# Routed experts on one core: 32 instead of 16 full tiles, five instead of four shared items in the expert loop, and scales placed behind the next addition

### What does this kernel compute?

```python
logits = flat @ router_w.T + router_bias            # 2048 tokens x 32 experts
topk_scores, topk_idx = top_k(softmax(logits), 4)   # 8192 (token, expert) pairs
topk_scores = topk_scores / topk_scores.sum(-1)
h = silu(einsum('nd,ehd->neh', flat, gate_w)) * einsum('nd,ehd->neh', flat, up_w)
expert_out = einsum('neh,edh->ned', h, down_w)
out = (expert_out[chosen] * topk_scores).sum(1)
out = out + silu(flat @ sgate_w.T) * (flat @ sup_w.T) @ sdown_w.T   # shared experts
x = layernorm(x + out)
```

### What does the change do?

32 blocks are full tiles instead of 16, and 48 are halves instead of 64. The added 16 are found when the last batch is counted (`find_more`), ahead of the loop. The search for the halves (`find_rest`) moves from ahead of the loop to its round g = 2, and the copy that makes the second table ready (`keep_rest`) with its matmuls (`rest_spread`) from g = 1 to g = 4. A fifth shared item is done in the loop, so three remain behind it. The reciprocal and shift of each batch (`last_scale`) stand behind the next batch's addition, and ScalarE's steps are exchanged to match.

```diff
-FULL_GROUPS = FULL_BLOCKS // 2
-REST_BLOCKS = BLOCKS - FULL_BLOCKS
+FULL_GROUPS = FULL_BLOCKS
+REST_BLOCKS = BLOCKS - 2 * FULL_BLOCKS
...
-            return EARLY_ITEMS + n if rest == 0 and 0 <= n < SHARED else None
+            return EARLY_ITEMS + n if rest == 0 and 0 <= n < LATE_ITEMS - EARLY_ITEMS else None
-        LATE_ITEMS = EARLY_ITEMS + SHARED
+        LATE_ITEMS = EARLY_ITEMS + SHARED + 1
...
 # SyncE
-            for n in range(FULL_BLOCKS // 8):
+            for n in range(2 * FULL_BLOCKS // 8):
+                tier, at = divmod(8 * n, FULL_BLOCKS)
+                if tier == 1 and at == 0:
+                    sp.wait_ge(t_ready, 2)
+                    sp.wait_ge(scattered, 16 * TILES * TOP_K * BATCH)
...
-            sp.wait_ge(t_ready, 2)
-            sp.wait_ge(scattered, 16 * TILES * TOP_K * BATCH)
...
 # TensorE
+                if at == 1:
+                    nc.tensor.matmul(psum[:, MISC_1, 2 * EXPERTS:4 * EXPERTS], full_of_e, expert_tri, start=True, stop=True)
...
-                if g == 1:
+                if g == 4:
                     rest_spread()
...
-            late_up(LATE_ITEMS + 3)
...
-            late_down(LATE_ITEMS + 3)
...
 # ScalarE
             for b in range(BATCH):
-                norm_std(2, b)
                 if b > 0:
                     last_norm(b - 1, TILES * (b - 1))
+                norm_std(2, b)
...
 # VectorE
+            def find_more():
+
+                dve.wait_ge(t_summed, 2)
+                full_sums = psum[:, MISC_1, 2 * EXPERTS:4 * EXPERTS].rearrange("p (n e) -> p n e", n=2)
+                chain(nc.vector.tensor_tensor(more, full_sums, full_before[:], ALU.subtract))
+                chain(nc.vector.tensor_scalar(more_before, more, float(FULL_BLOCKS), None, ALU.min))
+                chain(nc.vector.tensor_tensor(rest_base[:], more_before[:, 1, :], more_before[:, 0, :], ALU.subtract))
+                chain(nc.vector.scalar_tensor_tensor(rest_base[:], rest_base[:], float(P), more_base, ALU.mult, ALU.add))
+                chain(nc.vector.tensor_tensor(more_before, more_before, full_before[:], ALU.add))
+                chain(pick_full(more, more_base, more_diag))
...
                 if k == 6:
-                    find_rest()
+                    find_more()
...
-                if g == 1:
+                if g == 2:
+                    find_rest()
+                if g == 4:
                     keep_rest()
...
             for b in range(BATCH):
                 add_chosen(b)
+                if b > 0:
+                    last_scale(b - 1)
                 norm_stats(2, b)
-                last_scale(b)
+            last_scale(LAST_B)
```

More of the change, by code:

```diff
@@ L162, in layer_program @@
         full_diag = table_bufs[:, 8 * BLOCKS:8 * BLOCKS + 2 * FULL_BLOCKS].rearrange("p (c n) -> p c n", c=2)
-        full_int = sb("full_int", [1, 2, FULL_BLOCKS], I32)
+        more_diag = table_bufs[:, 8 * BLOCKS + 2 * FULL_BLOCKS:8 * BLOCKS + 4 * FULL_BLOCKS].rearrange("p (c n) -> p c n", c=2)
+        full_int = sb("full_int", [1, 2, 2, FULL_BLOCKS], I32)
+        full_of_e = qk_swap[0:EXPERTS, 0, 0, 0:P]
+        MORE = 8 * BLOCKS + 4 * FULL_BLOCKS
+        more, more_before = (table_bufs[:, MORE + 2 * EXPERTS * n:MORE + 2 * EXPERTS * (n + 1)]
+                             .rearrange("p (n e) -> p n e", n=2) for n in range(2))
+        more_base = table_bufs[:, MORE + 4 * EXPERTS:MORE + 5 * EXPERTS]
         started = sb("started", [P, 2, EXPERTS])
@@ L398, in _ @@
             sp.wait_ge(scattered, 16 * TILES * TOP_K * LAST_B)
-            for n in range(FULL_BLOCKS // 8):
+            for n in range(2 * FULL_BLOCKS // 8):
[3 more added lines that the diff above has]
+                    sp.wait_ge(scattered, 16 * TILES * TOP_K * BATCH)
                 _, starts = nc.values_load_multi_w_load_instructions(
-                    full_int[0:1, 1, 8 * n:8 * n + 8], engines=[mybir.EngineType.SP], min_val=0,
+                    full_int[0:1, tier, 1, at:at + 8], engines=[mybir.EngineType.SP], min_val=0,
                     max_val=EXPERTS * REGION - P, skip_runtime_bounds_check_because=IN_RANGE)
@@ L659, in rest_spread @@
                                      table_diag[:, 2, a, :], start=True, stop=True)
+                nc.tensor.matmul(psum[:, MISC_1, 5 * REST_BLOCKS:5 * REST_BLOCKS + 2 * FULL_BLOCKS], all_ones,
+                                 more_diag.rearrange("p c n -> p (c n)"), start=True, stop=True)
                 nc.tensor.matmul(psum[:, MISC_1, 0:4 * REST_BLOCKS], all_ones,
@@ L821, in mid_down @@
                 n = k % SHARED
-                if n == 0:
+                if k == EARLY_ITEMS:
                     pe.wait_ge(t_ready, 2)
+                if k == LAST_B * SHARED:
+                    pe.wait_ge(s_added, LAST_B)
                 for i in range(TILES):
                     mm = nc.tensor.matmul(psum[:, MID_Y, i * P:(i + 1) * P], hidden_s[:, k % 2, i * P:(i + 1) * P],
-                                          shared_sb[:, n, 2, :], start=(n == 0 and i == 0), stop=(n == SHARED - 1),
+                                          shared_sb[:, n, 2, :], start=(n == 0 and i == 0), stop=(k == LAST_B * SHARED - 1),
                                           skip_group_check=True)
@@ L831, in _ @@
                 if 0 <= g < FULL_GROUPS and g % 4 == 0:
+                    tier, at = divmod(2 * g, FULL_BLOCKS)
+                    if tier == 1 and at == 0:
+                        pe.wait_ge(t_ready, 2)
                     _, loaded = nc.values_load_multi_w_load_instructions(
-                        full_int[0:1, 0, 2 * g:2 * g + 8], engines=[mybir.EngineType.PE], min_val=0,
+                        full_int[0:1, tier, 0, at:at + 8], engines=[mybir.EngineType.PE], min_val=0,
                         max_val=EXPERTS - 1, skip_runtime_bounds_check_because=IN_RANGE)
@@ L859, in late_up @@
                     pe.wait_ge(s_hidden, k - 1)
-                nc.tensor.matmul(psum[:, LATE_GATE[k % 2], :], shared_sb[:, n, 0, :], xT[:, LAST_B, :], start=True, stop=True)\
+                nc.tensor.matmul(psum[:, LATE_GATE[(k - LATE_ITEMS) % 2], :], shared_sb[:, n, 0, :], xT[:, LAST_B, :], start=True, stop=True)\
                     .then_inc(s_gated, 1)
-                nc.tensor.matmul(psum[:, LATE_UP[k % 2], :], shared_sb[:, n, 1, :], xT[:, LAST_B, :], start=True, stop=True)\
+                nc.tensor.matmul(psum[:, LATE_UP[(k - LATE_ITEMS) % 2], :], shared_sb[:, n, 1, :], xT[:, LAST_B, :], start=True, stop=True)\
                     .then_inc(s_upped, 1)
@@ L867, in late_down @@
                 pe.wait_ge(s_hidden, k + 1)
-                n = k % SHARED
-                if n == 0:
-                    pe.wait_ge(s_added, BATCH - 1)
                 for i in range(TILES):
                     mm = nc.tensor.matmul(psum[:, LATE_Y, i * P:(i + 1) * P], hidden_s[:, k % 2, i * P:(i + 1) * P],
-                                          shared_sb[:, n, 2, :], start=(n == 0 and i == 0), stop=False, skip_group_check=True)
+                                          shared_sb[:, k % SHARED, 2, :], start=False, stop=False, skip_group_check=True)
                 mm.then_inc(s_downed, 1)
@@ L1065, in late_silu @@
                 positive(act, s_hidden, k - 1)
-                nc.scalar.activation(silu_s[:, k % 2, :], psum[:, LATE_GATE[k % 2], :], ACT.Silu).then_inc(s_silu, 1)
+                nc.scalar.activation(silu_s[:, k % 2, :], psum[:, LATE_GATE[(k - LATE_ITEMS) % 2], :], ACT.Silu).then_inc(s_silu, 1)
             def e_take(q):
@@ L1384, in count_tiles, with pick_full @@
                 chain(nc.vector.tensor_scalar(tiles_int[:], tiles_int[:], 6, None, ALU.arith_shift_right))
-                nc.vector.tensor_copy(tiles_of_e[:], tiles_int[:]).then_inc(t_counted, 1)
+                chain(nc.vector.tensor_copy(tiles_of_e[:], tiles_int[:]))
+                chain(nc.vector.tensor_copy(tiles_int[:], psum[0:EXPERTS, MISC_1, 0:P]))
+                chain(nc.vector.tensor_scalar(tiles_int[:], tiles_int[:], 7, None, ALU.arith_shift_right))
+                nc.vector.tensor_copy(full_of_e, tiles_int[:]).then_inc(t_counted, 1)
             add_to = table_add.rearrange("p (c a) -> p c a", c=3)
-            def find_full():
-                dve.wait_ge(t_summed, 1)
-                sums = psum[:, FULL_SUM, 0:2 * EXPERTS].rearrange("p (n e) -> p n e", n=2)
+            def pick_full(sums, base, diag):
                 nc.vector.tensor_scalar(below[:, :, 0, :], sums, row_no, None, ALU.is_le)
-                nc.vector.tensor_scalar(full_before[:], sums, float(FULL_BLOCKS), 2.0, ALU.min, ALU.mult)
-                nc.vector.tensor_copy(choice[:, 0, :], expert_no)
-                chain(nc.vector.scalar_tensor_tensor(choice[:, 1, :], sums[:, 0, :], -float(P), region_of, ALU.mult, ALU.add))
+                chain(nc.vector.scalar_tensor_tensor(choice[:, 1, :], sums[:, 0, :], -float(P), base, ALU.mult, ALU.add))
```

(33 more changed lines are left out.)

### What does the profiler show before the change?

One profiled execution on the slowest core, in us unless ns is written; L12 is line 12 of the kernel. 1 busy time (PEld: TensorE's weight loads), 2 busy tenths in 40 slices (PEclk: granted clock), 3 DMA queues, 4 the chain that ended last, 5 costly groups with the idle time before them and its releaser, 6 DMA issues.

```text
span 704.7 us, 13653 instructions
## 1 busy us (share of the span) xinstructions
PE 636.8 (90%) x4182; PEld 379.5 (54%) x4182; DVE 512.4 (73%) x1307; ACT 404.0 (57%) x989; POOL 470.0 (67%) x447
## 2 busy tenths in 40 slices
PE   4699999999999998999999999999997898876794
PEld 2355555555555555555555555565554675554451
DVE  6867787777877997787788878779878544554425
ACT  2556656566755655667565666656544256665623
POOL 6177776766666565578888689887273776666652
PEclk9999999999999999999999999999999999999998
DMA  6265445664444544641111221111039233333335
GB/s 231 88 209 174 158 154 164 210 209 164 150 150 153 183 136 149 209 144 43 43 44 48 63 50 47 44 43 43 7 101 366 78 98 95 96 96 93 81 139 193
DMA packets 56006, 87.14 MB, mean 124 GB/s; under 512 B 10240, under 2 KB 25856, under 8 KB 54784
## 3 DMA queue, kind: packets, MB, share of 16 engines
q1 hardware_dynamic: 30736, 37.77, 19.4%
q10 hardware_dynamic: 20592, 38.54, 14.9%
q0 software_dynamic: 4608, 9.97, 4.0%
HBM read 21.76 MB, written 48.76 MB: 100 GB/s over the span
## 4 chain that ended last, share of the span: by engine, by line
PE 58%; DVE 14%; SPq 12%; issue 7%; ACT 5%; POOL 2%; DMA 1%; DVEq 0%; ACTq 0%; POOLq 0%
PE psum L478 14%; PE psum L493 14%; PE psum L464 12%; SPq L421 10%; PE psum L596 4%; DVE neg_max L1227 3%; DVE x_tok L1253 3%; ACT arena L972 2%; POOL rows L1768 2%; PE psum L516 2%; PE psum L512 2%; PE psum L513 2%; SPq L414 1%; DVE probsT L1235 1%; DVE normed_tok L1155 1%
## 5 line engine op out<-in xcount | busy, mean ns | idle before, releaser
L972 ACT ACTIVATE arena<-psum,neg_max 128x512 f32<-128x512 f32 x256 | 173.7, 684 | 181.4 <-DVE neg_max L1227 181.4
L1227 DVE TENSOR_REDUCE neg_max<-psum 128x1 f32<-128x512 f32 x256 | 164.6, 685 | 87.1 <-PE psum L464 86.1
L478 PE MATMUL psum<-ident,arena 128*128 128x128 f32 x1024 | 140.6, 281 | 2.2 <-ACT probsT L991 1.9
L493 PE MATMUL psum<-probsT,arena 128*64 128x512 f32 x512 | 138.1, 618 | 0.0
L478 PEld LDWEIGHTS psum<-ident,arena 128*128 128x128 f32 x1024 | 110.3, 141 | 49.6 <-issue 39.6
L1818 POOL DMA_INDIRECT choices<-headT,y_idx x80 | 78.4, 979 | 36.9 <-issue 18.9
L1726 POOL TENSOR_TENSOR qk_flat<-qk_flat,rope_sb 128x512 f32<-128x512 f32 x30 | 38.4, 1280 | 82.2 <-DMA qk_swap<-qk_flat 82.2
L1235 DVE COPY probsT<-psum 128x512 f32<-128x512 f32 x128 | 87.0, 680 | 2.7 <-PE psum L478 2.7
L1740 POOL TENSOR_TENSOR qk_lo<-qk_flat,qk_hi 128x512 fp32r<-128x512 f32 x60 | 77.4, 1291 | 4.7
L991 ACT ACTIVATE probsT<-psum 128x512 f32<-128x512 f32 x128 | 76.2, 595 | 5.1 <-PE psum L478 5.1
L1253 DVE SCALAR_TENSOR_TENSOR x_tok<-psum,inv_sum,x_tok 128x128 f32<-128x128 f32 x256 | 71.4, 341 | 2.1 <-PE psum L596 2.0
(11 more groups left out here) (225 smaller groups left out, 1081.4 us busy)
## 6 DMA issues: line engine op xcount, KB each, us to landing
rows<-shared_sb ACTq DMA_DIRECT2D x36, 1024.0 KB, 6.4
qk_swap<-q_sin SPq DMA_DIRECT2D x120, 64.0 KB, 2.0
qk_swap<-qk_flat SPq DMA_DIRECT2D x120, 64.0 KB
arena<-in_expert_w SPq DMA_DIRECT2D x4, 1536.0 KB, 13.3
probsT<-rows SPq DMA_DIRECT2D x128, 36.0 KB
arena<-choices SPq DMA_DIRECT2D x4, 1024.0 KB, 7.8
choices<-headT,y_idx POOLq DMA_INDIRECT x80
probsT<-rows SPq DMA_DIRECT2D x16, 72.0 KB
```

Source lines behind the costliest of these rows:

```text
L478: mm = nc.tensor.transpose(psum[:, (TURN_A, TURN_B)[a], i * P:(i + 1) * P], probs[:, 2 * (p % 2) + a, i, j * P:(j + 1) * P], ident[:])
L493: mm = nc.tensor.matmul(psum[HALF_ROWS[a], MIX, :], v_sb[:, j, pair // TILES, col:col + HEAD_DIM], probsT[:, n % 2, a, :], start=(j == 0), ...
L972: nc.scalar.activation(probs[:, 2 * (s % 2) + a, j, :], psum[:, u % SCORE_BANKS, :], ACT.Exp, bias=neg_max[:, s % 2, a, j:j + 1], accum_ou ...
L1227: nc.vector.tensor_reduce(neg_max[:, s % 2, a, j:j + 1], psum[:, u % SCORE_BANKS, :], AX_X, ALU.max, negate=True).then_inc(maxed, 1)
```

### How long did it take before?

| what | value |
|---|---|
| time, median of 3 runs | 705.69 us (703.31 to 706.41) |
| profiled execution | 706.63 us |
| its span | 704.7 us |
| busy: PE, DVE, POOL, ACT | 90%, 73%, 67%, 57% |
| transfers of `probsT<-rows` on SyncE's queue | 16 of 72 KB, 128 of 36 KB |
| chain that ended last, SyncE's queue | 12% of the span, 10% at L421 |
| waits for `probsT<-rows`, 575 to 660 us: PE, PEld | 17.7 us, 23.5 us |
| last four additions (L1163) begin at | 689.45, 692.12, 694.79, 697.46 us |

### What was predicted before the run?

The prediction took SyncE's queue to set the pace where the change acts: about 5 us there (12.2 - 5.5 - 1.5) plus 1.5 and 0.5 in the tail, 7 us in all, giving 698.7 us, range 694.5 to 702.5.

### Faster or slower?

Run time stayed within half a per cent, down by 0.39%.

| | before | after |
|---|---|---|
| time, median of 20 runs each | 705.06 us (702.83 to 708.12) | 703.15 us (698.38 to 706.08) |
| ratio | | 0.9961, 95% interval 0.9943 to 0.9979 |
| profiled execution, its span | 706.63, 704.7 us | 704.68, 702.9 us |

The kernel is faster by 0.4% (0.2 to 0.6%, which is 1.5 to 4 us). 7 us had been forecast, and 703.15 us lies above the range of 694.5 to 702.5.

A forecast was written before the change was run, and what follows sets the result against it.

The forecast's parts named there:

- the queue to bound the stretch: SyncE's queue after the last scatter: 0.763 us an issue, 112 issues instead of 128, 85.5 instead of 97.7 us, 12.2 less.
- The table of the second stretch: Second table, made inside the loop: ready at about 572 us, so SyncE's queue starts its second stretch 5.5 us later.
- The seven buffers make the queue wait for scalings once, about 1.5 us.: SyncE's queue at the first groups of the second tier: one wait for scalings, about 1.5 us lost.
- The scatters of GpSimd: Row scatters behind SyncE's queue: they end earlier along with the queue, about 5 us.
- The tail: From the gather to the end: 1.5 us by the sum starting on the landing, 0.5 us by scaling behind the next addition.
- The way to a slower kernel: Waits in the loop feed on each other, table ready only at 580, GpSimd's scatters starve: 707 us; slower given 0.04.
- 5.2 us forecast for the queue: SyncE's queue ends 12.2 - 5.5 - 1.5, about 5 us, earlier: fewer issues, less the later start and the buffer wait.

### Why was the prediction wrong: the direction held, the size did not?

The forecast was 7 us; the medians differ by 1.9. The main cause of the measured outcome: SyncE's queue, which reads the tiles and set the pace, needs 112 issues instead of 128 after the last scatter, and its second stretch fell from 97.7 to 89.2 us; it starts 4.5 us later, so 4.0 us are left, and the end came 4.0 us earlier in the traces (137.1 instead of 141.1 us from the last scatter). What held back most of the rest were the seven buffers for the tiles read. With 12 buffers and nothing else changed the kernel took 695.02 us instead of 703.15 and ended 5.2 us earlier from the last scatter; with 12 buffers the kernel of before took 706.92 against 705.80, no gain. The buffers bind only since the change, and the forecast had allowed far too little for them.

- The forecast took the queue to bound the stretch, at 0.763 us an issue, so that 16 fewer issues are worth 12.2 us. Right for the half tiles (0.761 us after). A full issue was quicker than the forecast's 0.763: 16 of them took 9.4 us, about 0.6 each, where neither table nor buffers held them (in the run with 12 buffers and the list of full tiles ready early).
- The table of the second stretch was to be ready at 572 and the queue to start 5.5 us later. Nearly right: 573.07, and 4.5 us later. What followed from it was missed. Making the table early by itself, with seven buffers, turned the wait for the table into longer waits for buffers at the full tiles (5.7 to 11.2 us, in a trace that also had a stretch at half clock), and the kernel took 701.66 us, too near to 703.15 to tell them apart.
- "The seven buffers make the queue wait for scalings once, about 1.5 us." **This is the step that failed.** It waited six times, 6.7 us in all. Against the 85.5 us of issues, the second stretch took 89.2: 3.7 us over, where 1.5 had been allowed, and that after the full issues had given back some 3 us. The forecast had priced the queue and the scatters; it had not asked at what pace the loop frees a buffer. The queue may read a tile only when the group seven back has been scaled. A group's tile is turned two rounds before its own and scaled two rounds after it, so of seven buffers at least four or five are in use at any time, and a full group that the queue can issue in 1.2 us waits for a round of about 2 us, longer where a shared item or the table's search (3.4 us) stands in it. TensorE set that round: from 575 to 589 us it was busy for 13.6 of 14 us. With the shared items moved ten rounds later, six of these rounds took 12.8 us instead of 15.2.
- The scatters of GpSimd were to follow the queue. Nearly: the queue's last issue came 3.9 us earlier, the last scatter and the gather 3.1.
- The tail was to gain 1.5 us by one shared item less ahead of the sum and 0.5 by the later scales. It gave 0.9. Made alone on the kernel before, these edits gave 1.9 us in the trace, which the timed runs do not show (ratio 1.0000, 0.9967 to 1.0034), but in the changed kernel the second part of the gather landed 3.5 us after the first instead of 2.4. The same late second part was seen with 12 buffers (3.6 us), with the shared items ten rounds later (3.6) and with the early table alone (3.9), and not (2.4) with 12 buffers and the early table; what delays it stays open.
- The way to a slower kernel, the table ready only at 580 and GpSimd starved, did not happen: it was ready at 573.07, and from 566 to 620 us GpSimd waited 2.5 us for scaled results, 8.1 before.

Put together, in the profiled pair: 5.2 us forecast for the queue became 4.0, the scatters gave back 0.9, and the tail gave 0.9 instead of 2.0, which makes 4.0 us. The timed runs show less, 1.9 us (medians) to 2.8 (ratio). One trace of each kernel does not settle that distance: the kernel of before with 12 buffers, which the timed runs show no faster, ended 139.1 us from the last scatter in its trace and the kernel of before 141.1. So the terms above hold to about 2 us, and the change's own worth is what the 20 runs show, 0.2 to 0.6%.

Whole executions differ by more than the loop. In the profiled pair the spans are only 1.8 us apart, because the last scatter came 2.2 us later in the one after. The change does not seem to be the reason: in the four other traces of kernels with the new tables the last scatter came at 561.4 to 564.7 us, in the three without at 562.3 to 563.6. The granted clock was lower in two windows of the attention; these are the rows of 30 to 50 us, before and then after (the last three figures of a line are the granted clock, the DMA share and GB/s):

```profile
30.00:40.00 10.00, 6.88 (x40) 4.15 (x40) 7.19 (x16) 6.49 (x17) 1.29 (x1) 1.00 0.73 253
40.00:50.00 10.00, 9.55 (x57) 5.17 (x55) 6.89 (x12) 6.40 (x17) 8.32 (x8) 1.00 0.55 168
```

```profile
30.00:40.00 10.00, 7.03 (x28) 4.46 (x28) 6.02 (x13) 5.12 (x14) 1.27 (x1) 0.71 0.75 257
40.00:50.00 10.00, 10.00 (x58) 5.86 (x58) 6.32 (x11) 5.90 (x15) 8.21 (x7) 0.95 0.28 75
```

A gap that repeats on the engine that should be saturated is how the Trainium skill (Perfetto Trace Analysis, "Optimization Strategy") says a lack of room for the next tile can look; this trace agrees, with five waits at the full tiles' issue, all ended by a scaling. The Trainium skill also says (DMA: Bandwidth & Descriptors, "Anatomy of one DMA") that a semaphore wait happens on the issuing sequencer, before the transfer is handed over. The trace agrees: the 5.7 us stand as idle time of SyncE's queue ahead of its issues.

### What carries over to other kernels?

When a queue that sets the pace is made faster, look at once for what it will wait for next: count the rounds for which a buffer is held, multiply by the length of a round, and compare with the buffers there are times the new issue time. Here, as an estimate from the traces, that is about 5 rounds of 2 to 2.5 us, 10 to 12.5 us, against 7 x 1.2 = 8.4 us for full groups, 12 x 1.2 = 14.4 us with 12 buffers, and 7 x 4 x 0.76 = 21 us for the halves of before. A view without any wait for a buffer (before: none in 97 us) says only that the old pace needed no more, not that the buffers have room. And compare traces from a moment that both kernels share, since a stretch of half clock ahead of the change can be as large as the effect; even then two traces differed by 2 us where the timed runs showed nothing.

### What did the runs show of the hardware?

- The granted clock differs between executions of one kernel: in the 20 runs after, the mean clock went from 0.980 to 0.996 and the time from 705.9 to 698.4 us. The half clock (the 0.50 level, 1.2 of 2.4 GHz) came at other places in each profiled execution: at 30 to 50 us, or, in the run with the early table, at 560 to 565 us in the first rounds of the loop, after TensorE had been busy for 2.75 of 5 us; with 12 buffers it had been busy for 2.82 of the same 5 us, and the clock stayed at 1.00. At half clock a group's four matmuls took 2.05 us instead of 1.03. With 12 buffers and the early table, TensorE stood idle for 5.7 us ahead of the last sum, the granted clock was 0.50 in the 5 us around its start, and the sum's 16 matmuls took 9.8 us.
- A transfer of 72 KB is issued faster than one of 36 KB: 0.33 us against 0.47 us for the issue itself. The full tile covers 128 partitions, the half tile 64. Both medians are from the line of the issue, before and after alike:

```profile
L417 SPq DMA_DIRECT2D probsT<-rows x32: 332/333/453, 541.4 to 587.7; - x32
```

```profile
L429 SPq DMA_DIRECT2D probsT<-rows x96: 468/468/1731, 589.7 to 662.3; - x96
```
